# First phase dealt out anew over its eight slots, with joint exponentials and the radius on VectorE

### What is the reference?

```python
# x: (32, 256, 128); 16 heads of 8 channels
def attn_a(x, ...):                      # gets _layernorm(x)
    kv = _ln(x, kvn_w, kvn_b) @ kv_w + kv_b
    q = _ln(x, qn_w, qn_b) @ q_w + q_b
    q, k = _rotary(q, x, rh_w, rh_b), _rotary(k, x, rh_w, rh_b)
    # _rotary: radius = clip((x @ rh_w + rh_b) / 100, 0.5, 2.0), then a rotation by cos and sin, times radius
    qn, kn = _ln(q, ln_w, ln_b), _ln(k, ln_w, ln_b)      # over the 8 channels of a head
    attn = softmax(qn @ kn.T / sqrt(8))
    return (attn @ v) @ out_w + out_b

def ffn(x, ...):                         # gets _layernorm(x)
    x_prev = x shifted by one token
    xr, xk = mu_r * x + (1 - mu_r) * x_prev, mu_k * x + (1 - mu_k) * x_prev
    return sigmoid(xr @ W_r.T) * (square(relu(xk @ W_k.T)) @ W_v.T)

x = x + attn_a(_layernorm(x))
x = x + ffn(_layernorm(x))
x = x + attn_b(_layernorm(x))
x = x + ffn(_layernorm(x))
```

### What does the change do?

- One exponential a slot over both halves (1,024 columns) instead of two over 512; the semaphore `exp` counts one a slot.
- The radius: ScalarE's two small operations are replaced by one of VectorE (a product with `rr`), the bias and the lower clip go into GpSimd's clip, and the upper clip into `variance` on VectorE, as a maximum.
- The query and key projection is split: its first half goes to slot 7 of the round before, its second half stays in slot 0. It writes `psB` instead of `psA`.
- TensorE: the transposed maxima go to `psV`, behind the product with the values; the transposed `FZ` goes to `psA` and ahead of the variance in slot 3; `on_t` and `z_t` move from slot 5 to 4, and `out_proj` from slot 6 to 5.
- ScalarE: `max_parts` moves from slot 0 to 1, all four copies of `fz_t` stand in slot 3, `on_t` and `z_t` in slot 4.
- VectorE: `fstats` and `faffine` move from slot 1 to slot 7 of the round before, around `gv`; `sums` from slot 6 to slot 1 of the next round; `x1` stands ahead of `normed`.
- GpSimd: `fpower` and `fz` come first in a round.

```diff
-    def shifted_bank(b, p, s):
-
-        return psS[:, s, :, :] if b == B - 2 and p % 2 == 1 else psE[s]
+    def shifted_banks(b, p):
+
+        return (psS if b == B - 2 and p % 2 == 1 else psEE)[:]
+
+    def q_bank(b):
+
+        return psA if b < 2 else psB
+
+    def fz_bank(b):
+
+        if b == B - 2:
+            return psEE[:, 0, 0, :]
+        return psC[:, 0:T] if b == B - 1 else psA[:, 0:T]
 
     def score_banks(b, p):
...
                 if b == 0:
                     pe.wait_ge(init_in, 16 * len(INITS))
             if b == B - 2 and p > 0:
-                wait(pe, "exp", b, per=2 * NP, done=2 * p - 2)
+                wait(pe, "exp", b, per=NP, done=p - 1)
                 wait(pe, "max", B - 1, per=NP)
             else:
-                wait(pe, "exp", b, per=2 * NP, done=2 * p)
+                wait(pe, "exp", b, per=NP, done=p)
             for kt in range(NT):
...
 
         def max_t(b):
             wait(pe, "max", b, per=NP)
-            wait(pe, "normed", b + 2)
-            nc.tensor.transpose(psB[0:32, T:T + P], MX[:, b % 2, :], ident[:]).then_inc(S["mxT_ps"], 1)
+            wait(pe, "mT", b - 1)
+            nc.tensor.transpose(psV[0:32, T:T + P], MX[:, b % 2, :], ident[:]).then_inc(S["mxT_ps"], 1)
 
         def zt_bank(b):
...
-        def proj_q(b):
-            wait(pe, "gv", b - 7)
+        def proj_q(b, part):
             if b == 0:
                 pe.wait_ge(S["bcol"], 1)
                 pe.wait_ge(S["wall"], 2)
             wait(pe, "zT", b)
-            if 1 <= b < 7:
+            if b == 1:
                 wait(pe, "square", b - 1)
                 wait(pe, "centred", b - 1)
-            nc.tensor.matmul(psA[:, 0:T], wall[:, 0:P], ZT1[:], start=True, stop=True)
-            nc.tensor.matmul(psA[:, T:2 * T], wall[:, P:2 * P], ZT1[:], start=True, stop=True).then_inc(S["q_ps"], 1)
+            if b >= 2:
+                wait(pe, "normed", b - 1)
+            mm = nc.tensor.matmul(q_bank(b)[:, part * T:(part + 1) * T], wall[:, part * P:(part + 1) * P], ZT1[:], start=True, stop=True)
+            if part == 1:
+                mm.then_inc(S["q_ps"], 1)
 
         def proj_v(b):
...
         def centre(b):
             wait(pe, "cosed", b)
             wait(pe, "sined", b)
+            wait(pe, "square", b - 1)
+            wait(pe, "centred", b - 1)
+            wait(pe, "gv", b - 7)
             nc.tensor.matmul(psA[:], centre_w[:, 0, :], YC[:], start=True, stop=False)
             nc.tensor.matmul(psA[:], centre_w[:, 1, :], YS[:], start=False, stop=True).then_inc(S["c_ps"], 1)
 
         def var(b):
             wait(pe, "square", b)
...
             if b == B - 1:
                 wait(pe, "x1", b)
             elif b == B - 2:
-                wait(pe, "exp", B - 1, per=2 * NP)
+                wait(pe, "exp", B - 1, per=NP)
             else:
-                wait(pe, "on", b + 1)
+                wait(pe, "square", b + 6)
+                wait(pe, "centred", b + 6)
+                wait(pe, "gv", b - 1)
             for t in range(NT):
-                to = psE[0][:, 0, t * P:(t + 1) * P] if b == B - 2 else psC[:, t * P:(t + 1) * P]
-                mm = nc.tensor.transpose(to, FZ[:, t, :], ident[:])
+                mm = nc.tensor.transpose(fz_bank(b)[:, t * P:(t + 1) * P], FZ[:, t, :], ident[:])
             mm.then_inc(S["fzT_ps"], 1)
 
         def ffn_kr(b):
             if b == 0:
                 pe.wait_ge(S["prep"], 4)
-            wait(pe, "square", b + 6)
-            wait(pe, "centred", b + 6)
-            if b >= B - 6:
-                wait(pe, "gv", b - 1)
+            wait(pe, "gv", b - 1)
+            wait(pe, "fzT", b, per=4)
             wait(pe, "mixed", b, per=2, done=1)
             nc.tensor.matmul(psA[:, 0:T], wk_t[:], FX[:, 1, :], start=True, stop=True)
...
             for p in range(NP):
                 if on(c - 2):
                     scores(c - 2, p)
+                    if c == 3 and p > 0:
+                        wait(pe, "mT", 0)
                     keep_busy({2: 1, 3: 1}.get(c, 0), psV[:, 0:T])
                 if on(c - 4):
                     shifted(c - 4, p)
                 if p == 0:
                     if on(c):
-                        proj_q(c)
+                        proj_q(c, 1)
+                    if on(c - 5):
+                        pv(c - 5, 3)
                     if on(c - 3):
                         max_t(c - 3)
-                    if on(c - 5):
-                        pv(c - 5, 3)
                 if p == 1:
                     if on(c):
                         centre(c)
...
                     if on(c - 4):
                         pv(c - 4, 0)
                 if p == 3:
+                    if on(c - 6):
+                        fz_t(c - 6)
                     if on(c):
                         var(c)
-                    if on(c - 6):
-                        fz_t(c - 6)
                 if p == 4:
                     if on(c - 4):
                         pv(c - 4, 1)
-                if p == 5:
                     if on(c - 5):
                         on_t(c - 5)
                     if on(c + 1):
                         z_t(c + 1)
+                if p == 5:
                     if on(c - 6):
                         ffn_kr(c - 6)
+                    if on(c - 5):
+                        out_proj(c - 5)
                 if p == 6:
                     if on(c - 4):
                         pv(c - 4, 2)
                     if on(c):
                         hr_t(c)
-                    if on(c - 5):
-                        out_proj(c - 5)
                 if p == 7:
                     if on(c - 6):
                         ffn_v(c - 6)
                     if on(c + 1):
                         proj_v(c + 1)
+                        proj_q(c + 1, 0)
                 yield c, p
 
...
                 wait(act, "pv_ps", b, per=NG, done=g - 1)
             for s in range(2):
                 wait(act, f"e{s}_ps", b, per=NP, done=p + 1)
-                nc.scalar.activation(PT[:, g % 2, :, h + s, :], shifted_bank(b, p, s), ACT.Exp).then_inc(S["exp"], 1)
+            nc.scalar.activation(PT[:, g % 2, :, h:h + 2, :].rearrange("q k s t -> q s k t"), shifted_banks(b, p), ACT.Exp).then_inc(S["exp"], 1)
 
         def ot(b, half):
...
 
         def max_parts(b):
             wait(act, "mxT_ps", b)
+            wait(act, "pv_ps", b - 2, per=NG)
             wait(act, "ml", b - 1)
-            nc.scalar.activation(MT[:], psB[0:32, T:T + P], ACT.Copy, scale=-1.0).then_inc(S["mT"], 1)
+            nc.scalar.activation(MT[:], psV[0:32, T:T + P], ACT.Copy, scale=-1.0).then_inc(S["mT"], 1)
             wait_dma(act, max_out, b - 1, dmas=2)
             wait(act, "mT", b)
...
 
         def proj_v(b):
             wait(act, "vp_ps", b)
-            wait(act, "rr", b)
-            wait(act, "erad", b - 1)
-            if b == 0:
-                act.wait_ge(S["wall"], 4)
-            for t in range(NT):
-                nc.scalar.activation(rad[:, t:t + 1], psC[:, t * (P + 1) + P:(t + 1) * (P + 1)], ACT.Identity, scale=rr[:, t:t + 1], bias=rhb[:, 0:1]).then_inc(S["rad"], 1)
             wait(act, "pv_ps", b - UV, per=NG)
             if b < UV:
...
             for p in range(NP):
                 if on(c - 4):
                     exps(c - 4, p)
-                if p == 0:
-                    if on(c - 3):
-                        max_parts(c - 3)
                 if p == 1:
                     if on(c - 5):
                         ot(c - 5, 1)
+                    if on(c - 3):
+                        max_parts(c - 3)
                     if on(c):
                         centred(c)
                         squared(c)
                 if p == 3:
                     if 0 <= c - 6 < B - 4:
                         fz_t(c - 6, 1)
+                        fz_t(c - 6, 0)
                 if p == 4:
-                    if 0 <= c - 6 < B - 4:
-                        fz_t(c - 6, 0)
                     if on(c - 4):
                         ot(c - 4, 0)
-                if p == 5:
                     if on(c - 5):
                         on_t(c - 5)
                     if on(c + 1):
                         z_t(c + 1)
+                if p == 5:
                     if on(c):
                         spread(c)
...
             wait(dve, "q_ps", b)
             wait(dve, "c_ps", b - 1)
-            nc.vector.tensor_tensor(YC[:].rearrange("q (k t) -> q k t", k=2), psA[:].rearrange("q (k t) -> q k t", k=2),
+            nc.vector.tensor_tensor(YC[:].rearrange("q (k t) -> q k t", k=2), q_bank(b)[:].rearrange("q (k t) -> q k t", k=2),
                                     cosT[:].unsqueeze(1).broadcast_to([P, 2, T]), ALU.mult).then_inc(S["cosed"], 1)
 
         def sine(b):
             wait(dve, "q_ps", b)
             wait(dve, "c_ps", b - 1)
-            nc.vector.tensor_tensor(YS[:].rearrange("q (k t) -> q k t", k=2), psA[:].rearrange("q (k t) -> q k t", k=2),
```

(81 more changed lines are left out.)

3 lines of the change are left out of this document (removed).

### What does the profiler show before the change?

How to read it: one execution, slowest core, us unless ns; L and a number is a source line. 1 busy time by engine, 2 the same in 40 slices (tenths; PEclk the granted TensorE clock), 3 DMA queues, 4 the chain that set the end, 5 groups by cost and what they waited for, 6 DMA issues and landing times.

```text
span 1353.2 us, 32463 instructions
## 1 busy us (share of the span) xinstructions
PE 1279.3 (95%) x10587; PEld 852.1 (63%) x10587; DVE 1075.2 (79%) x2278; ACT 901.6 (67%) x2504; POOL 505.4 (37%) x816
## 2 busy tenths in 40 slices
PE   7889999999999999988999999999999998999996
PEld 5445555555555555545566666666666665888885
DVE  4788888888888888866787888788878875787875
ACT  2278888888888888876566556655655563556563
POOL 5446666666676666532111111111111100333332
PEclk9899999999999999999999999999999999999998
DMA  2322222223333322210100110010001001233231
GB/s 69 91 77 77 77 76 75 79 81 86 85 91 97 98 73 83 74 53 17 32 28 25 33 50 29 24 33 25 29 25 32 17 17 33 83 86 91 85 88 31
DMA packets 102107, 79.66 MB, mean 59 GB/s; under 512 B 13798, under 2 KB 95271, under 8 KB 101943
## 3 DMA queue, kind: packets, MB, share of 16 engines
q1 hardware_dynamic: 100964, 77.05, 19.7%
q10 hardware_dynamic: 978, 0.54, 0.2%
HBM read 49.76 MB, written 27.79 MB: 57 GB/s over the span
## 4 chain that ended last, share of the span: by engine, by line
PE 49%; issue 1%; DVE 1%; ACT 1%; POOL 0%; POOLq 0%; DVEq 0%; ACTq 0%
PE b_psZ L1422 4%; PE b_psD L1343 4%; PE b_psZ L1354 4%; PE b_g L1406 4%; PE d_psH L1953 4%; PE b_g L1393 4%; PE d_psO L1962 4%; PE b_psM L1455 2%; PE b_psR L1399 2%; PE b_psL L1384 2%; PE b_psR L1415 2%; PE b_psD L1445 2%; PE b_psM L1467 1%; PE d_psV L1994 1%; PE b_psM L1475 1%
## 5 line engine op out<-in xcount | busy, mean ns | idle before, releaser
L809 DVE TENSOR_REDUCE a_MX<-a_psS 128x4 f32<-128x1024 f32 x248 | 303.4, 1223 | 66.4 <-PE a_psS L311 66.3
L605 ACT ACTIVATE a_PT<-a_psE 128x512 f32<-128x512 f32 x504 | 275.1, 604 | 59.2 <-PE a_psE L328 56.2
L1819 POOL TENSOR_TENSOR b_SWB<-b_b2col,b_SW 128x128 f32<-128x128 f32 x65 | 38.8, 597 | 356.1 <-ACT b_SW L1538 356.1
L342 PE MATMUL a_psV<-a_PT,a_VX 128*32 128x256 f32 x2048 | 137.1, 385 | 0.2 <-ACT a_PT L605 0.2
L1557 ACT ACTIVATE b_TH<-b_psZ 128x512 f32<-128x512 f32 x65 | 38.9, 598 | 128.1 <-PE b_psZ L1354 124.4
L311 PE MATMUL a_psS<-a_KS,a_QS 48*128 48x256 f16 x992 | 97.5, 274 | 24.1 <-DVE a_MX L809 21.6
L328 PE MATMUL a_psE<-a_QS,a_KS 50*128 50x256 bf16 x1008 | 97.3, 269 | 3.1 <-ACT a_PT L605 3.1
L311 PEld LDWEIGHTS a_psS<-a_KS,a_QS 48*128 48x128 bf16 x992 | 29.2, 94 | 105.1 <-DVE a_MX L809 65.9
L1577 ACT ACTIVATE b_PR<-b_psL,b_mx 128x128 f32<-128x128 f32 x260 | 93.1, 369 | 0.9
L342 PEld LDWEIGHTS a_psV<-a_PT,a_VX 128*32 128x32 f32 x2048 | 53.4, 109 | 50.5 <-issue 27.5
L1705 DVE SCALAR_TENSOR_TENSOR b_HH<-b_TH,b_psZ 128x512 f32<-128x512 f32 x65 | 44.8, 689 | 44.0 <-ACT b_TH L1557 44.0
(11 more groups left out here) (301 smaller groups left out, 3358.1 us busy)
## 6 DMA issues: line engine op xcount, KB each, us to landing
a_KS<-kparts SPq DMA_DIRECT2D x63, 192.0 KB
a_QS<-qparts SPq DMA_DIRECT2D x126, 96.0 KB
qparts<-a_QP SPq DMA_DIRECT2D x64, 96.0 KB, 2.2
a_X<-x_in SPq DMA_DIRECT2D x32, 128.0 KB, 2.2
kparts<-a_KP SPq DMA_DIRECT2D x64, 64.0 KB, 2.1
x<-a_X SPq DMA_DIRECT2D x32, 128.0 KB, 1.8
b_X<-x SPq DMA_DIRECT2D x32, 128.0 KB, 2.1
zT<-b_XT SPq DMA_DIRECT2D x32, 128.0 KB, 1.7
```

The lines of the kernel that those rows point to most:

```text
L342: mm = nc.tensor.matmul(psV[32 * h:32 * h + 32, 0:T], VX[:, b % UV, kt, at:at + 32], PT[:, gg, kt, h, :], start=(gg == 0 and kt == 0), sto ...
L605: nc.scalar.activation(PT[:, g % 2, :, h + s, :], shifted_bank(b, p, s), ACT.Exp).then_inc(S["exp"], 1)
L809: nc.vector.reduce_max(MX[:, b % 2, :].rearrange("q (s n) -> q s n", s=2)[:, :, 2 * p:2 * p + 2], score_banks(b, p)[:], AX.X).then_inc(S[" ...
```

### What were the times without the change?

| | |
|---|---|
| median of 3 runs | 1355.65 us (1352.78 to 1355.92) |
| profiled execution | 1355.03 us, span 1353.2 us |
| busy share of the span | PE 95%, PE weight load 63%, DVE 79%, ACT 67%, POOL 37% |
| 110 to 400 us, in the first phase (290.00 us) | PE 276.69, DVE 251.51, ACT 249.60, POOL 194.06 us busy |
| 760 to 1060 us, after it (300.00 us) | PE 300.00, DVE 242.97, ACT 176.61, POOL 37.69 us busy |

### What did the forecast say?

The prediction took a loop of TensorE scores and VectorE reductions, lengthened by three stalls, as the bound: 0.3 + 0.3 + 0.2 less 0.2 us credit is 0.6 us a round, 28 rounds, 1355.65 + 17 = 1372 us, range 1338 to 1392.

### Faster or slower?

The kernel now needs 0.58% less time.

The changed kernel took 1347.27 us, the median of 4 runs (1346.9 to 1347.45), against 1355.45 us (1352.78 to 1355.92) for the kernel before: a ratio of 0.9942, with a 95% interval of 0.9929 to 0.9956. The forecast was 1372 us, slower.

A forecast was written before the change was run, and what follows sets the result against it.

The forecast's parts named there:

- the shift copies: ScalarE, all four copies before slot 4's exponential: about 1 us later, 0.5 us stall for shifted scores, 0.3 us net a round.
- the statistics on VectorE: Second norm's statistics and scaling, about 0.6 us between slot 7's and slot 0's reductions, against 0.32 us idle: 0.3 us more.
- the head transposes: Transposed scales last in slot 6, so their product delays slot 7's reduction by perhaps 0.2 us, an estimate.
- 0.2 us of credit: Gain allowed each round for lighter ScalarE and a lighter slot 0 on TensorE: 0.2 us.
- a part-payment of 0.2 us: Slot 6 loses the output projection, partly returning the copies' 0.5 us stall, leaving 0.3 us net.
- stalls that fall into slack and evener TensorE slots: Strongest opposing case: new order's slack absorbs stalls, evened TensorE slots save 0.5 us a round, 1342 us; chance of faster 0.29.
- One exponential a slot instead of two: ScalarE: two exponentials already overlap, 1.08 us together; one over 1,024 columns should take about the same, so little gain.
- Relief of TensorE in slot 0 would not shorten the path to centring: VectorE's chain runs through cosine and sine into centring, 2.76 us after the reduction began; less TensorE work doesn't shorten it.

### Why was the forecast wrong?

**The measured cause.** The change is 0.6% faster because TensorE, which works its list in order and sets the length of most slots, has less to do, and less to wait for, in the long slots. A round has eight slots, and the shortest loop of scores and reduction takes 1.81 us. Slots 0, 5 and 6 went from 2.72, 2.42 and 2.58 us to 2.39, 2.10 and 2.13; slots 1, 4 and 7 from 2.46, 1.81 and 1.96 to 2.53, 2.13 and 2.37. That is 17.89 to 17.59 us a round, and 0.30 us times 28 rounds is 8.4 us. Undoing single parts in the changed kernel shows what carries each slot. With both halves of the projection back in slot 0, that slot grew by 0.43 us and slot 7 lost 0.30; with the output projection and the transposes back, slot 6 grew by 0.45 and slot 4 lost 0.19. Added work is partly free where a slot had been waiting for VectorE: slot 4, at whose end the next scores' weights had stood 0.68 us for the reduction, took on four transposes, which take 0.65 us, for 0.32 us of slot.

**The steps that failed.** The forecast was 0.6 us a round slower: losses of 0.3 us for the shift copies, 0.3 us for the statistics on VectorE and 0.2 us for the head transposes, less 0.2 us of credit. The round became 0.30 us shorter. Three steps failed. VectorE's chain was taken for what bounds the stretch from slot 7 to slot 0, where TensorE bounds it. The duration of a copy was taken for its cost, and the work that covers the copies was undercounted. And TensorE's gains in slots 0, 5 and 6, 1.10 us together, stood at 0.2 us of credit and a part-payment of 0.2 us. The measured 1347.3 us lies inside the stated range of 1338 to 1392, but on the other side of the kernel before. The forecast had named this side itself: stalls that fall into slack and evener TensorE slots, worth 0.5 us a round and 1342 us. That mechanism is the one that was measured, at 0.30 us.

**The forecast left out most of what TensorE gains.** Nowhere did it price slot 5's wait of 0.36 us for the last shift copy, which the trace before shows, nor the 0.45 us that the output projection's leaving takes off slot 6, except as a part-payment for a stall. Neither is a gain by itself. With the wait alone removed (FZ, the normed input of the feed-forward layer, transposed into another bank) slot 5 lost only 0.08 us, because TensorE then stood 0.46 us for GpSimd's sum of the same copies. With the transposes and the output projection put back into the changed kernel, slot 6 took 2.58 us again and the round 0.13 us more.

**Four shift copies (ScalarE's copies of the transposed FZ, from which GpSimd mixes each token with the one before) ahead of slot 4's exponential: 0.3 us a round, forecast. The mechanism was right, and hidden here.** On the kernel before, the copies brought together (with only FZ's bank changed) made TensorE stand 0.77 us for the exponential and the round 0.34 us longer than with the bank alone. In the changed kernel hardly anything of this wait is left (slot 5's shifted scores start 0.25 us into their slot, 0.1 us later than before), for four reasons. The copies start 0.36 us apart though each lasts 0.48 to 0.50: I had taken the duration for the cost. The transposes in slot 4 fill the time: with them back in slot 5, TensorE stood 0.33 us a round for the exponential. FZ is transposed ahead of the variance, so that the copies start 0.25 us sooner: with it behind, TensorE stood 0.39 us, and slot 5 took 2.35 us instead of 2.10. And there is one exponential: with two, slot 5 took 2.22 us. Splitting the copies again in the changed kernel cost 0.09 us a round, because TensorE then waits 0.40 us for GpSimd's sum.

The Trainium skill, in "ScalarE: Activation LUTs", section "What ACT_TABLE_LOAD costs", says that back-to-back ACTIVATEs (ScalarE's instructions, the copies among them) overlap by about 93 ns. The traces agree in kind and show more: 0.12 to 0.14 us between the copies.

**One exponential a slot instead of two is worth little: right, a little undersized.** It takes 1.03 us against 1.08 for two; alone it shortened the round by 0.07 us, with a time that can't be told from before (ratio 0.9983 to 1.0005), and undone in the changed kernel it cost 0.08 us a round.

By the same section of the Trainium skill an ACTIVATE with immediate scale and bias takes 186 ns + 0.833 ns an element, which makes an estimate of 1,039 ns for 1,024 elements; the measured mean of 1,034 ns agrees.

**The second norm's statistics on VectorE between slots 7 and 0: 0.3 us a round, forecast. Wrong.** It was taken that VectorE's chain bounds this stretch. But slot 0's reduction began 0.50 us into its slot before and 0.52 us after: it waits for TensorE's scores in both. Slot 7 is TensorE's: it took on half a projection, and its product with GpSimd's square came to wait, 0.51 us a round at the weight load. In that time the statistics are free. Doubling them cost 0.19 us of their 0.42, so 0.2 us of slack had been left. And with the ReLU moved ahead, so that the square is early, slot 7 fell to 2.08 us with the statistics in place. The statistics were not moved back alone, so their own price is not measured.

**Relief of TensorE in slot 0 would not shorten the path to centring: wrong by 0.24 us.** I read slot 0's reduction, the cosine and sine products up to centring as VectorE's chain. But the sine product had ended at 306.00 and centring began at 306.26, because TensorE was late with slot 1's scores. With half the projection gone centring came 2.52 us after the reduction instead of 2.76, and with both halves in slot 0 again it came after 2.84. Net it is a small gain, though: with both halves in slot 0 again the round grew by 0.07 us only, since slot 7 gets the other half.

**The head transposes last in slot 6: 0.2 us, forecast; 0.1 us measured.** Slot 7's reduction began 0.71 us into its slot instead of 0.60.

**What I did not see is that the parts need each other.** Moving the radius from ScalarE to VectorE, alone, cost 0.36 us a round (1362.8 us), as GpSimd waits 0.84 us for it with FZ behind. The changed kernel avoids this by putting FZ first, which it can, as I read the order of the rows, because the statistics come two slots earlier. With only GpSimd's order put back the changed kernel took 1421 us. FZ's new bank, the four copies together, and the moved transposes and output projection, all in one kernel but without the rest, gave 1356.7 us: no gain. A sum of single prices, each against the old order, could not have given the result. The new places of `sums` and `max_parts` and the projection's new bank were never undone, so what they are worth stays open.

### What carries over to other kernels?

In a software pipeline with slots, measure each slot's length against its shortest possible loop, and name for each what holds it; moving work from a slot that is over the loop into one that is at it can then cost less than it saves. Price an operation in a back-to-back sequence by the distance between starts. After a reordering, look for the engine that has become late: here ReLU and tanh on ScalarE, moved from slot 6 to the end of slot 5, gave 6 us more (1341.3 us, ratio to the kernel before 0.9903, 0.9886 to 0.9919). Don't rank such orders by TensorE's idle time: it was 9.1 us in 200 before, 3.3 in the changed kernel, and 1.8 with the copies split again, where the round was longer than in the changed kernel (17.68 us against 17.59).

### What was not expected of the hardware?

Where TensorE stood longest, with GpSimd's old order put back into the changed kernel, the granted clock was 0.92 on average from 200 to 400 us, while all others had 1.00 there:

```profile
200.00:400.00 200.00, 184.63 (x1744) 105.02 (x1736) 156.38 (x294) 145.22 (x264) 114.72 (x183) 0.92 0.24 69
```

Ahead of it were waits of 1.44 us for FZ, one in slot 3 of every round there, and just behind each TensorE ran for about 3 us at 0.50, which is 1.2 GHz and the lower of its two levels. The 2.9 us that a round lost fall nearly in halves: slot 3 grew by 1.41 us with the wait, and slot 4, with no change of its own work, by 1.54 us at the lower clock (3.67 against 2.13). So a wait of 1.44 us, once in a round of 20.5 us, goes with a loss of twice its length. In the other kernels TensorE's matmuls stood for 0.5 us at most from 200 to 400 us, and the granted clock was 1.00 there. That the wait brings the clock down is read from their coming together in every round; a kernel with a wait in between did not run.
